# Cross attention: mask scaled per unit on GpSimd, add, scale and extreme value in one VectorE instruction

### What is the reference?

```python
q = (hidden_states @ Wq + bq).reshape(b, s, NH, HD).transpose(0, 2, 1, 3)
...
q = _rmsnorm(q, qn_w)
k = _rmsnorm(k, kn_w)
scale = 1.0 / np.sqrt(HD).astype(np.float32)
scores = jnp.einsum('bhsd,bhed->bhse', q, k) * scale
scores = scores + attention_mask[:, None, :, :]
probs = jax.nn.softmax(scores.astype(jnp.float32), axis=-1).astype(q.dtype)
out = jnp.einsum('bhse,bhed->bhsd', probs, v)
```

### What was edited?

The reciprocal of the row's factor, `qiv`, is made on GpSimd, and for every unit GpSimd multiplies the mask by it, negated, into one of two buffers. The scores come negated out of TensorE, since the gain folded into the keys changes sign. VectorE then computes (negated scores + scaled mask) times `qrs` and its minimum over the keys in one instruction; ScalarE takes the exponential with scale -1. The separate maximum is gone.

```diff
@@ -1287,7 +1287,7 @@
                     (w_key, w_value)[s]["lo"]()
                 if s == 1:
                     small_wait(dve)
-                    nc.vector.scalar_tensor_tensor(out=gain[:], in0=small["qn"][:], scalar=float(HD) ** -0.5,
+                    nc.vector.scalar_tensor_tensor(out=gain[:], in0=small["qn"][:], scalar=-float(HD) ** -0.5,
                                                    in1=small["kn"][:], op0=ALU.mult, op1=ALU.mult).then_inc(made.sem, 1)
                     dve.wait_ge(made.sem, made.upto(8))
                 quant(2 * s + 1)
@@ -1368,7 +1368,9 @@
         qh, ql = ([sb(f"{ph}_q{s}{n}", [P, GH, N], F32R, ctx) for n in range(2)] for s in "hl")
         qsq = [sb(f"{ph}_qsq{n}", [P, N], F32, ctx) for n in range(2)]
         qms = [sb(f"{ph}_qms{n}", [S, G], F32, ctx) for n in range(2)]
-        qrs = [sb(f"{ph}_qrs{n}", [S, GH, G], F32, ctx) for n in range(2)]
+        qrs, qiv = ([sb(f"{ph}_{c}{n}", [S, GH, G], F32, ctx) for n in range(2)] for c in ("qrs", "qiv"))
+        MR = 2
+        qmask = [sb(f"{ph}_qmask{n}", [S, S2], F32, ctx) for n in range(MR)]
         E = [sb(f"{ph}_e{n}", [S, 3 * P], F32, ctx) for n in range(4)]
         nm, sm, rs = ([sb(f"{ph}_{c}{n}", [S, 1], F32, ctx) for n in range(4)] for c in ("nm", "sm", "rs"))
         eT = [sb(f"{ph}_eT{n}", [P, 3, N], F32, ctx) for n in range(2)]
@@ -1392,9 +1394,11 @@
         row16 = lambda name: Signal(f"{ph}_{name}", 16)
         w_hi, w_lo = (Signal(f"{ph}_{c}", 2 * NKV * 4) for c in ("w_hi", "w_lo"))
         x_turned, x_hi, x_lo = (row16(c) for c in ("x_turned", "x_hi", "x_lo"))
-        q_full, q_hi, q_lo, q_sum, q_mean, q_rs = (head(c) for c in ("q_full", "q_hi", "q_lo", "q_sum", "q_mean", "q_rs"))
-        scored, masked, maxed, exped, recip, scaled, turned, copied = (
-            unit(c) for c in ("scored", "masked", "maxed", "exped", "recip", "scaled", "turned", "copied"))
+        q_full, q_hi, q_lo, q_sum, q_mean, q_pow, q_rs = (
+            head(c) for c in ("q_full", "q_hi", "q_lo", "q_sum", "q_mean", "q_pow", "q_rs"))
+        mask_scaled = unit("mask_scaled")
+        scored, masked, exped, recip, scaled, turned, copied = (
+            unit(c) for c in ("scored", "masked", "exped", "recip", "scaled", "turned", "copied"))
         attended, z_hi, z_lo = (Signal(f"{ph}_{c}", NQ) for c in ("attended", "z_hi", "z_lo"))
         y_full, y_added = head("y_full"), head("y_added")
         tail_turned, added, stats_made, mv_made, eps_added, rstd_made, normed = (
@@ -1755,8 +1759,8 @@
                     nc.scalar.activation(E[o % 4][:, 0:S2], E[o % 4][:, 0:S2], ACT.Copy, scale=rs[o % 4][:])\
                         .then_inc(scaled.sem, 1)
                 if n < NU:
-                    since(act, maxed, n)
-                    nc.scalar.activation(E[n % 4][:, 0:S2], E[n % 4][:, 0:S2], ACT.Exp, bias=nm[n % 4][:],
+                    since(act, masked, n)
+                    nc.scalar.activation(E[n % 4][:, 0:S2], E[n % 4][:, 0:S2], ACT.Exp, bias=nm[n % 4][:], scale=-1.0,
                                          accum_out=sm[n % 4][:]).then_inc(exped.sem, 1)
 
         def do_dve():
@@ -1843,15 +1847,12 @@
                     j, hh = divmod(r, GH)
                     since(dve, scored, n)
                     since(dve, turned, n - 4)
-                    if j == 0:
-                        since(dve, q_rs, GH * g + hh)
-                    nc.vector.scalar_tensor_tensor(out=E[n % 4][:, 0:S2], in0=score_bank[n % 2][0:S, 0:S2],
-                                                   scalar=qrs[g % 2][:, hh, j:j + 1], in1=small["mask"][:],
-                                                   op0=ALU.mult, op1=ALU.add).then_inc(masked.sem, 1)
+                    since(dve, mask_scaled, n)
+                    nc.vector.tensor_tensor_reduce(out=E[n % 4][:, 0:S2], in0=score_bank[n % 2][0:S, 0:S2], in1=qmask[n % MR][:],
+                                                   scale=qrs[g % 2][:, hh, j:j + 1], scalar=3.0e38, op0=ALU.add, op1=ALU.min,
+                                                   accum_out=nm[n % 4][:]).then_inc(masked.sem, 1)
                     if sum_at(n) is not None:
                         query_mean(sum_at(n), n)
-                    since(dve, masked, n)
-                    nc.vector.tensor_reduce(nm[n % 4][:], E[n % 4][:, 0:S2], AX, ALU.max, negate=True).then_inc(maxed.sem, 1)
                 if n >= 10 and n % 4 == 2 and (n - 10) // 4 < NQ:
                     out_lo((n - 10) // 4)
                 if r in (3, 6, 9, 12) and g + 1 < NG:
@@ -1879,13 +1880,29 @@
                 g, hh = divmod(h, GH)
                 since(pool, q_mean, h)
                 since(pool, masked, 16 * (g - 1) - 1)
-                nc.gpsimd.tensor_tensor(qrs[g % 2][:, hh, :], qms[h % 2][:], minus_half[0:S, 0:G], ALU.pow).then_inc(q_rs.sem, 1)
-
+                nc.gpsimd.tensor_tensor(qrs[g % 2][:, hh, :], qms[h % 2][:], minus_half[0:S, 0:G], ALU.pow).then_inc(q_pow.sem, 1)
+                since(pool, q_pow, h)
+                nc.gpsimd.tensor_tensor(qiv[g % 2][:, hh, :], qms[h % 2][:], qrs[g % 2][:, hh, :], ALU.mult).then_inc(q_rs.sem, 1)
+
+            def scale_mask(n):
+
+                g, r = divmod(n, 16)
+                j, hh = divmod(r, GH)
+                if j == 0:
+                    since(pool, q_rs, GH * g + hh)
+                since(pool, masked, n - MR)
+                nc.gpsimd.tensor_scalar(qmask[n % MR][:], small["mask"][:], qiv[g % 2][:, hh, j:j + 1], -1.0,
+                                        ALU.mult, ALU.mult).then_inc(mask_scaled.sem, 1)
+
+            small_wait(pool)
             for h in range(GH):
                 query_rs(h)
+            scale_mask(0)
             for n in range(NT):
                 if n < NU and sum_at(n) is not None:
                     query_rs(sum_at(n))
+                if n + 1 < NU:
+                    scale_mask(n + 1)
                 for i in range(NC):
                     k = n - 32 * i - 2
                     if 0 <= k < 32:
@@ -1902,8 +1919,8 @@
         finish(ph, dict(early=early, sp=do_sp, pe=do_pe, act=do_act, dve=do_dve, pool=do_pool),
                [(s_.sem, s_.upto(s_.events - 1)) for s_ in out_in] + [qz.stored()])
         for s_ in (x_in + kt_in + v_in + xt_in + res_in + out_in
-                   + [xt_out, made, w_hi, w_lo, x_turned, x_hi, x_lo, q_full, q_hi, q_lo, q_sum, q_mean, q_rs,
-                      scored, masked, maxed, exped, recip, scaled, turned, copied, attended, z_hi, z_lo, y_full, y_added,
+                   + [xt_out, made, w_hi, w_lo, x_turned, x_hi, x_lo, q_full, q_hi, q_lo, q_sum, q_mean, q_pow, q_rs, mask_scaled,
+                      scored, masked, exped, recip, scaled, turned, copied, attended, z_hi, z_lo, y_full, y_added,
                       tail_turned, added, stats_made, mv_made, eps_added, rstd_made, normed]):
             s_.hand_back()
         ctx.close()
```

### What did one profiled run look like?

The page is one execution under the profiler, slowest core; times in us unless marked ns, Lnnn a source line. Parts: engine busy times, 40 slices in busy tenths (PEclk is TensorE's granted clock), DMA queues, the critical chain, the costliest instruction groups (busy, mean ns, idle before and its releaser), DMA issues.

```text
span 2980.0 us, 47796 instructions
## 1 busy us (share of the span) xinstructions
PE 2716.9 (91%) x15794; PEld 2427.6 (81%) x15794; DVE 2012.0 (68%) x3921; ACT 1663.1 (56%) x4244; POOL 1809.6 (61%) x2193
## 2 busy tenths in 40 slices
PE   8699999987999999998599799999999995979998
PEld 7588788866888888876499688899888884869998
DVE  5477777755887888887456565767767776864334
ACT  2255555545888887776265365666656652643222
POOL 0277777743676666766156198999999995630000
PEclk9799999988999999999799899999999997989999
DMA  6635455454333323322421422222212212532101
GB/s 213 203 111 164 146 155 168 140 164 129 128 117 115 117 82 116 119 84 92 123 81 35 133 70 90 73 73 76 70 59 65 76 33 92 175 117 72 34 28 34
DMA packets 209284, 310.75 MB, mean 104 GB/s; under 512 B 47350, under 2 KB 104738, under 8 KB 206930
## 3 DMA queue, kind: packets, MB, share of 16 engines
q1 hardware_dynamic: 209042, 307.70, 32.9%
HBM read 211.27 MB, written 96.37 MB: 103 GB/s over the span
## 4 chain that ended last, share of the span: by engine, by line
PE 56%; POOL 14%; DVE 14%; issue 5%; DMA 5%; ACT 4%; SPq 1%; POOLq 0%; ACTq 0%; DVEq 0%
PE bank L171 10%; PE bank L172 10%; PE bank L173 10%; PE bank L1624 4%; POOL mh_quant_d L750 4%; PE bank L1608 2%; PE bank L1565 2%; POOL mh_quant_d L744 2%; POOL mh_quant_d L746 2%; POOL mh_quant_d L748 2%; POOL me_rl L3176 2%; PE bank L2094 2%; PE bank L2095 2%; PE bank L2111 2%; PE bank L2112 2%
## 5 line engine op out<-in xcount | busy, mean ns | idle before, releaser
L750 POOL TENSOR_TENSOR mh_quant_d<-mh_quant_a,mh_quant_d 128x512 f32<-128x512 f32 x208 | 283.5, 1363 | 17.4
L728 DVE TENSOR_REDUCE mh_quant_err<-mh_quant_d 128x8 f32<-128x512 f32 x256 | 173.7, 679 | 66.4 <-ACT mh_quant_d L825 64.4
L825 ACT ACTIVATE mh_quant_d<-mh_quant_d 128x512 f32<-128x512 f32 x256 | 161.8, 633 | 59.9 <-POOL mh_quant_d L750 59.8
L2324 POOL TENSOR_TENSOR fq_var<-fq_mv,eps_ln 100x1 f32<-100x1 f32 x16 | 3.7, 229 | 314.9 <-DVE fq_mv L2267 314.9
L1608 PE MATMUL bank<-ga_eT,ga_v 128*128 128x400 f32 (+1 forms) x384 | 168.1, 520 | 11.7 <-DVE ga_zl L1795 11.7
L744 POOL TENSOR_SCALAR mh_quant_d<-mh_quant_a 128x512 f32<-128x512 f32 x208 | 152.0, 731 | 44.0 <-DVE mh_quant_a L711 34.5
L1565 PE MATMUL bank<-ga_xt,ga_wqh 128*128 128x400 f32 x512 | 177.1, 408 | 1.6 <-DVE ga_xt L167 1.6
L1759 ACT ACTIVATE ga_e<-ga_e,ga_nm 100x361 f32<-100x361 f32 x256 | 152.7, 596 | 42.0 <-DVE ga_nm L1854 40.2
L783 POOL TENSOR_TENSOR ga_quant_d<-ga_quant_a,ga_quant_near 128x512 f32<-128x512 f32 x128 | 165.2, 1290 | 14.9 <-DVE ga_quant_err L728 4.5
L1882 POOL TENSOR_TENSOR ga_qrs<-ga_qms,minus_half 100x4 f32<-100x4 f32 x64 | 68.1, 1063 | 159.0 <-DVE ga_qms L1789 159.0
L1755 ACT ACTIVATE ga_e<-ga_e,ga_rs 100x361 f32<-100x361 f32 x256 | 152.6, 596 | 18.8 <-DVE ga_rs L1836 18.8
(11 more groups left out here) (435 smaller groups left out, 10332.5 us busy)
## 6 DMA issues: line engine op xcount, KB each, us to landing
keys_turned<-kv_kt SPq DMA_DIRECT2D x16, 1448.0 KB, 5.7
ga_kt<-keys_turned SPq DMA_DIRECT2D x64, 362.0 KB, 3.0
ga_xt<-x_turned SPq DMA_DIRECT2D x48, 400.0 KB, 4.9
mh_xt<-x_turned SPq DMA_DIRECT2D x48, 400.0 KB, 5.1
kv_rows<-qkv SPq DMA_DIRECT2D x50, 320.0 KB, 3.2
qkv<-m_rows SPq DMA_DIRECT2D x16, 960.0 KB
raw<-x SPq DMA_DIRECT2D x64, 200.0 KB
kv_ctx<-in_ctx SPq DMA_DIRECT2D x32, 256.0 KB, 4.7
```

Source lines behind the costliest of these rows:

```text
L728: nc.vector.tensor_reduce(self.of(self.err, i)[:, s, :], self.error(i, s), AX, ALU.add).then_inc(self.summed.sem, 1)
L750: nc.gpsimd.tensor_tensor(e, a[:], e, ALU.subtract).then_inc(self.diff.sem, 1)
L825: nc.scalar.activation(self.error(i, s), self.error(i, s), ACT.Square).then_inc(self.squared.sem, 1)
```

### What were the times without the change?

| | before |
|---|---|
| time, median of 3 | 2986.93 us |
| span of the profiled execution | 2980.0 us |
| TensorE (PE) busy | 2716.9 us, 91% |
| VectorE (DVE) busy | 2012.0 us, 68% |
| GpSimd (POOL) busy | 1809.6 us, 61% |
| ScalarE (ACT) busy | 1663.1 us, 56% |
| chain that ended last | PE 56%, POOL 14%, DVE 14% |

### Did it help?

The edit cost 0.87% of the run time.

The changed kernel takes 3010.97 us (median of 4 runs, 3010.61 to 3011.83); the kernel before, run beside it, 2986.55 us. The ratio is 1.0087, 95% interval 1.0072 to 1.0101: slower by 24 us.

A forecast was written before the change was run, and what follows sets the result against it. The prediction took TensorE to bound cross attention. From 2987 us it added 4 us for delays from GpSimd's added work and subtracted 9 us for the shorter softmax loop: 2982 us, range 2967 to 3004.

The forecast's parts named there:

- TensorE sets the pace: Cross attention, 860 to 960 us: TensorE busy 97.74 of 100 us, so other engines count only where TensorE waits for them.
- some 96% taken: GpSimd in cross attention: 22 more on 70.50 of 100 us busy, plus short gaps, some 96% of the stage.
- the scores run about one unit ahead of VectorE, which absorbs most; I charge 4 us: Cross attention: later masks and quantiser differences mostly absorbed by the scores' lead over VectorE; 4 us of loss.
- The route that the prediction named first: Quantiser's difference 1 us later after a new query's mean, so ScalarE's squaring waits more and holds up an exponential.
- The gain: Softmax loop without the 0.529 us maximum: work ends half a microsecond earlier in some 29 waits; 9 us credited.
- the 22 us in which TensorE waited for VectorE at three places: TensorE's waits in cross attention: sum for ql 6.1 us, attention times values for zl 10.0, output projection for accumulator 6.1.
- The mask product: GpSimd, one per unit, 256 in all: estimated at 0.48 us each from the one of 512 columns (0.665 us).
- the 0.07 us allowed for the start of each: GpSimd's mask products: 0.07 us to start, added to the 0.48 us estimated for each of 256.
- the tiny product, guessed at 0.25 us: GpSimd, behind each power (1.067 us): one added tiny product, guessed at 0.25 us.
- some 155 forecast: GpSimd's added work, mask products and tiny products together: some 155 us in a stage of 700.
- The other side: Nearly full GpSimd passes delays by mask and squaring to TensorE, gain stays out: about 3003 us; chance of slower 0.32.
- 1 us per group of 16 units: Cross attention, case for slower: GpSimd's delays passed to TensorE cost 1 us per group of 16 units and more.

### Why was the prediction wrong?

It forecast 2982 us (2967 to 3004), faster; the kernel took 3011, slower by 24.

**Main cause of the outcome.** GpSimd's added work, a mask product for each of 256 units and a tiny product behind each power, costs 44 us of the kernel's time: with the fused instruction alone and no such work the kernel took 2966 us, with it 3011. The same work put into the kernel before, its masks read by nobody, cost 47 us. Cutting the mask product to 16 of 361 columns, with every wait kept, brought 28 us back. Between 860 and 960 us, GpSimd's busy time rose from 70.50 to 90.20 us, and ScalarE's and VectorE's lists stand behind its results: ScalarE's wait for them at the quantiser's squaring rose from 10.7 to 87.2 us, VectorE's at the mask from nothing to 21.8.

**What bounds the stage: right at the start, not after the change.** The prediction said that TensorE sets the pace, at 97.74 of 100 us. That held before. It also worked out that GpSimd would be some 96% taken, which came out about right (90.20 busy and some 5 in short gaps), and then treated it as an engine off the path. TensorE fell from 96.96 to 94.95 of 100 us busy on average from 760 to 1260 us. With squaring later and masks made two units ahead GpSimd was 93.73 of 100 us busy, 99 with its gaps, and the kernel took 2977 us; with the same squaring and no such work, 2951. Fullness is not all of it: with the mask product cut to 16 columns GpSimd was busy only 80.84 of 100 us, and its added work still cost 16 us. There it had time to spare on average and still delivered late: ScalarE's wait for the quantiser's difference was 45.9 us, against 20.4 without the added work.

**The step that failed: "the scores run about one unit ahead of VectorE, which absorbs most; I charge 4 us".** This term priced the delays that GpSimd's added work hands on. The charge should have been 44. Why the lead did not absorb them is argued, not shown by a run: it can absorb a single delay, but not a shortage. By arithmetic, an engine with 4% to spare catches up 0.11 us in a unit of 2.73 us and needs nine units for a hold of 1 us, while a new query's power comes every third unit in slots 5 to 14. The route that the prediction named first is real: ScalarE's wait for the quantiser's difference went from 10.7 to 87.2 us. It is not the whole. Squaring one unit later cut it to 6.7 us and returned 27 us, but it gave 6 us to the kernel before and 15 us to the one with the fused instruction alone, and VectorE's wait for the mask went from 21.8 to 117.6 us. GpSimd's work still cost 33 us there. How these 33 us divide between the mask wait and late differences is not settled: making the masks earlier returned 5 us, and with masks that nobody reads, in the kernel with the separate maximum and the same later squaring, the work still cost 20.

**The gain: right in kind, half in size.** It credited 9 us for a softmax loop that is shorter by a 0.529 us maximum. With the fused instruction alone the gain was 17 us, and TensorE was busy 98.37 of 100 us from 760 to 1260 us against 96.96. The credit went by the 22 us in which TensorE waited for VectorE at three places, and took less than half of them. In the window 710 to 1440 us these waits were 26.4 us before and 13.3 with the fused instruction alone, so they account for 13 of the 17 us; where the rest came from is not shown.

**The mask product: estimated at 0.48 us, measured at 0.622.** It was scaled by columns from one of 512 columns (0.665 us). But with 16 columns it had a median of 277 ns and with 361 of 573, so by a straight line some 260 ns don't scale with the columns (277 - 16 x 296 / 345). That line would give 702 ns at 512 columns, more than the 625 to 634 ns of the quantiser's products with constants: either the product with one factor per row is a dearer form, or the line does not hold that far, and no run here tells which. The other 0.05 us, mean over median, come from long ones (below). Over 256 units the mask products took 36 us more than assumed. But the 0.07 us allowed for the start of each, 18 us in all, did not show (GpSimd idled 0.2 us in total ahead of the masks without a release), and the tiny product, guessed at 0.25 us, took 0.20. So the added work was 170 us against some 155 forecast, a small miss beside that of the charge. The fused instruction was rightly taken at the old one's 0.594 us; its accumulator read of 0.082 us was left out.

On the fixed part, the Trainium skill, "GPSIMD Engine Reference", section 3.1, says that each GpSimd instruction pays for its dispatch, a broadcast and the call of a software wrapper, and for a join at which all eight cores must signal. The 277 ns that 16 columns still take agree in kind; no run here separates the two.

**The other side was named, and too short.** The prediction's strongest case for slower, GpSimd nearly full and passing its delays on by mask and squaring, at 3003 us, is what happened in kind; how much went by the mask is open. Its price of 1 us per group of 16 units should have been 44 / 16 = 2.8 us, and its assumption that the gain stays out was not needed.

### What carries over to other kernels?

Before moving work to an idle engine, fill in its new load with the gaps between its instructions: if it comes within a few per cent of the pace-setting engine's, count it as a second pace-setter and don't let a lead of one unit excuse it. Even well below that it is not free: at 81 of 100 us busy, the added work still cost 16 us here. Scale a short instruction with a fixed part, from rows of at least two widths and of the same form. If a wait vanishes when one reader is moved later, run the same edit on the kernel before, and look where the wait went, before calling it the cause.

### What did the runs show of the hardware?

VectorE instructions with two inputs in SBUF (the memory that both engines work from) and GpSimd's run into each other. The quantiser's (w x -1) max w on VectorE has a median of 680 ns before, and after the change

```profile
L708 DVE SCALAR_TENSOR_TENSOR ga_quant_a<-ga_quant_w x8: 686/1696/1775, 713.6 to 1343.8; 128x512 f32<-128x512 f32 x8
```

and the mask product, mostly 573 ns, went up to 1116 ns:

```profile
L1894 POOL TENSOR_SCALAR ga_qmask<-ga_mask,ga_qiv x256: 562/573/1116, 704.2 to 1431.6; 100x361 f32<-100x361 f32 x128
```

One such meeting, VectorE's instructions in the timeline and then GpSimd's (start us, us):

```profile
978.88 1.72 DVE L708 SCALAR_TENSOR_TENSOR ga_quant_a<-ga_quant_w 128x512 f32<-128x512 f32 x1
980.63 0.94 DVE L711 TENSOR_TENSOR ga_quant_a<-ga_quant_a,ga_quant_rbase 128x512 f32<-128x512 f32 x1
```

```profile
978.76 1.30 POOL L783 TENSOR_TENSOR ga_quant_d<-ga_quant_a,ga_quant_near 128x512 f32<-128x512 f32 x1
980.03 1.00 POOL L1894 TENSOR_SCALAR ga_qmask<-ga_mask,ga_qiv 100x361 f32<-100x361 f32 x1
```

VectorE's 0.68 us work, begun at 978.88, ends at 980.60, 1.04 us late; GpSimd's difference, begun before it, ran until 980.06, 1.18 us after that start. The mask behind it then took 1.00 us instead of 0.57.

The Trainium skill, "SBUF — State Buffer", section "SBUF: two separate sides", says that a VectorE instruction with two SBUF inputs and a GpSimd instruction that reads SBUF take one shared port pair in turn, whole instructions at a time. The trace agrees within 0.14 us, with 1.04 us lost to 1.18 us that the other had left, and the fused instruction, whose one input is in PSUM, stays at 595 ns. The size is small: (622 - 573) ns x 254 = 12 us of GpSimd, and 8 x 0.74 us = 6 us on the VectorE group that grew most (mean 1417 ns against 681), part of the 44 us. GpSimd's four groups of the quantiser took no longer than before, 407.0 against 410.9 us. No run took this alone away.

Unexpected also: the changed kernel with squaring one unit later carries a wait of 117.6 us in 128 pieces on VectorE and takes the time of the kernel before (2983 us). Longer waits off TensorE were no measure of lost time.
